# Order of the first groups' preparation in a fused attention and feed-forward kernel

**Profiler page.** The page is one execution under the profiler, slowest core; times in us unless marked ns, Lnnn a source line. Parts: engine busy times, 40 slices in busy tenths (PEclk is TensorE's granted clock), DMA queues, the critical chain, the costliest instruction groups (busy, mean ns, idle before and its releaser), DMA issues.

```text
span 248.4 us, 4379 instructions; the slowest of 8 cores (241.2 to 248.4 us)
## 1 busy us (share of the span) xinstructions
PE 224.4 (90%) x1484; PEld 147.0 (59%) x1484; DVE 162.7 (66%) x388; ACT 144.1 (58%) x250; POOL 114.0 (46%) x189
## 2 busy tenths in 40 slices
PE   6577999899899999998879799999999999879995
PEld 6443456454445554355756475766767576645985
DVE  4497379896888778353564965868668584725471
ACT  2143123276686646867159788796877869553052
POOL 6177913999930002810431045638264463821062
PEclk9798559999999999999999999999999999997999
DMA  6999101001001000000000402153452536240001
GB/s 153 260 262 329 58 3 42 0 0 45 1 13 33 0 3 0 3 0 3 0 1 0 84 3 42 10 77 26 60 37 50 44 52 80 18 27 0 3 0 42
DMA packets 9877, 11.58 MB, mean 47 GB/s; under 512 B 1408, under 2 KB 7168, under 8 KB 9728
## 3 DMA queue, kind: packets, MB, share of 16 engines
q1 hardware_dynamic: 9856, 11.31, 23.8%
HBM read 6.32 MB, written 0.26 MB: 26 GB/s over the span
## 4 chain that ended last, share of the span: by engine, by line
PE 68%; DVE 13%; ACT 6%; DMA 5%; issue 4%; SPq 2%; POOL 0%; DVEq 0%; ACTq 0%
PE bank L726 8%; PE bank L762 7%; PE bank L771 6%; PE bank L969 6%; PE bank L921 4%; DMA x_all<-in_x_all 4%; PE bank L955 4%; PE bank L732 3%; PE bank L957 3%; PE bank L996 3%; ACT b_k L1225 3%; PE bank L848 2%; PE bank L685 2%; SPq L409 2%; PE bank L938 2%
## 5 line engine op out<-in xcount | busy, mean ns | idle before, releaser
L1393 DVE TENSOR_REDUCE a_neg_max<-bank 128x1 f32<-128x512 f32 x64 | 42.4, 686 | 15.8 <-PE bank L726 15.4
L1172 ACT ACTIVATE a_probs<-bank 128x512 f32<-128x512 f32 x64 | 36.7, 600 | 20.6 <-PE bank L762 19.6
L582 POOL TENSOR_SCALAR_AFFINE_SELECT a_probs<-a_probs 128x256 f32<-128x256 f32 x32 | 13.7, 428 | 49.2 <-ACT a_probs L1244 46.5
L555 POOL TENSOR_TENSOR f_rstd<-f_var,minus_half 128x2 f32<-128x2 f32 x8 | 5.5, 704 | 50.4 <-DVE f_var L1440 50.4
L732 PE MATMUL bank<-a_select 128*128 128x256 f32 x108 | 21.5, 327 | 3.1 <-ACT a_select L1261 3.1
L955 PE MATMUL bank<-b_q,b_k 128*128 128x512 f32 (+1 forms) x64 | 22.6, 364 | 1.1 <-ACT a_probs L1244 0.6
L1512 DVE SCALAR_TENSOR_TENSOR b_k<-bank,later_consts,b_k 64x512 fp32r<-64x512 f32 x16 | 12.0, 748 | 16.1 <-ACT b_k L1225 16.0
L732 PEld LDWEIGHTS bank<-a_select 128*128 128x128 f32 x108 | 17.7, 217 | 8.1 <-issue 4.1
L1225 ACT ACTIVATE b_k<-bank,later_consts 64x512 fp32r<-64x512 f32 x32 | 21.9, 684 | 0.8
L921 PE MATMUL bank<-b_k,b_q 128*128 128x256 f32 (+1 forms) x64 | 19.3, 363 | 1.2 <-ACT b_k L1225 0.3
L957 PE MATMUL bank<-b_q,b_k 128*128 128x512 f32 (+1 forms) x64 | 20.0, 328 | 0.0
(11 more groups left out here) (191 smaller groups left out, 523.1 us busy)
## 6 DMA issues: line engine op xcount, KB each, us to landing
b_q<-b_q SPq DMA_DIRECT2D x8, 256.0 KB, 3.7
x_all<-in_x_all SPq DMA_DIRECT2D x3, 512.0 KB, 10.4
a_probs<-b_recip_den SPq DMA_DIRECT2D x48, 32.0 KB, 3.3
b_raw<-in_wqk_b SPq DMA_DIRECT2D x1, 1024.0 KB, 12.5
wide_consts<-in_wide SPq DMA_DIRECT2D x1, 704.0 KB, 12.6
first_consts<-in_first SPq DMA_DIRECT2D x1, 516.5 KB, 7.2
x_all<-in_x_all SPq DMA_DIRECT2D x2, 256.0 KB, 2.9
fc_q<-in_fc_q SPq DMA_DIRECT2D x2, 256.0 KB, 12.2
```

The source lines that it names most:

```text
L1172: nc.scalar.activation(PR[kt][:, p, :], score_bank(n)[:], ACT.Exp, scale=SCALE_A).then_inc(exp_done, 1)
L1393: nc.vector.tensor_reduce(NMW[g % 2][:, qt, 32 * p:32 * p + 1], pM[n % 3][:], AX.X, ALU.max, negate=True)\
```

**Timings so far.**

| | before |
|---|---|
| time, median of 2 | 250.77 us |
| time of the profiled execution | 250.21 us |
| span of its slowest core (core 7) | 248.4 us |
| spans of its 8 cores | 241.2 to 248.4 us |
| busy, TensorE | 224.4 us (90%), 1484 matmuls |
| busy, VectorE | 162.7 us (66%) |
| busy, ScalarE | 144.1 us (58%) |
| busy, GpSimd | 114.0 us (46%) |
| chain that ended last | TensorE 68%, VectorE 13%, ScalarE 6%, DMA 5%, issue 4% |

**Computes.**

```python
x = x + attn_a(layernorm(x))   # 8 batches, 512 tokens, width 128, 16 heads of 8, rotary q and k
x = x + ffn(layernorm(x))      # 128 -> 512 -> 128, silu, int32 weights dequantized
x = x + attn_b(layernorm(x))   # 16 heads of 64, causal
x = x + ffn(layernorm(x))

# attn_a, q, k, v of shape (1, B, H, N, 8)
attn = softmax(einsum('abhqd,abhkd->abhqk', q, k) * 8 ** -0.5)
out = einsum('abhqk,bhkd->abhqd', attn, v)
out = swapaxes(out, 1, 2).reshape(B, N, D) @ proj_w.T + proj_b
```

**Modification.** The constants come in two transfers, the first one ahead of the second batch. Everything that group 0 needs up to its stacks is written ahead of group 1's transpositions, and group 1's projection, rotation and selection stand in the loop. The keys of pairs 0 and 1 of group 0 are copied by ScalarE, and all maximum units read the padded keys over 128 rows, where the first six had read 32 rows. GpSimd clears the padded rows of groups 0 and 1 earlier and no longer makes group 1's low part, which VectorE makes. One more batch has its statistics in the loop. The fill matmuls change in number and place, and so do the steps and PSUM banks of the groups.

```diff
         pQK = [bank[4], bank[2], bank[7], bank[7]]
-        pV = [bank[4], bank[3], bank[7], bank[7]]
-        pSel = [(bank[7], bank[5]), (bank[2], bank[4]), (bank[7], bank[7]), (bank[7], bank[7])]
+        pV = [bank[4], bank[4], bank[7], bank[7]]
+        pSel = [(bank[7], bank[5]), (bank[3], bank[2]), (bank[7], bank[7]), (bank[7], bank[7])]
...
         STEPS = {
-            "turn_x0": {2: -10, 3: 7}, "turn_x1": {2: -9, 3: 9}, "project": {2: -7, 3: 11}, "rotate": {2: -6, 3: 12},
-            "project_v": {0: -19, 1: -13, 2: -5, 3: 13}, "turn_v": {0: -17, 1: -11, 2: -3, 3: 15},
-            "values": {0: -16, 1: -10, 2: -2, 3: 15},
-            "select_q": {1: -16, 2: 0, 3: 17}, "select_k": {1: -14, 2: 4, 3: 19},
+            "turn_x0": {2: -12, 3: 8}, "turn_x1": {2: -7, 3: 11},
+            "project": {1: -19, 2: -6, 3: 13},
+            "rotate": {1: -19, 2: -6, 3: 12},
+            "project_v": {0: -18, 1: -11, 2: -4, 3: 14},
+            "turn_v": {0: -13, 1: -8, 2: -2, 3: 15},
+            "values": {0: -13, 1: -6, 2: -2, 3: 14},
+            "select_q": {1: -16, 2: 0, 3: 17}, "select_k": {1: -12, 2: 4, 3: 20},
         }
-        LAST_STATISTICS = -AHEAD + 4
+        LAST_STATISTICS = -AHEAD
+        LATE_BATCHES = 3
...
-                for p in range(GP):
+                for p in range(GP) if g else (2, 3):
...
+            split = columns(FIRST, "sel_q").start
             load_batches(0, 1)
+            sp.dma_start(C1[:, 0:split], d["first"][:, 0:split]).then_inc(first_in, 16)
             load_batches(1, 1)
-            sp.dma_start(C1[:], d["first"]).then_inc(first_in, 16)
+            sp.dma_start(C1[:, split:], d["first"][:, split:]).then_inc(tables_in, 16)
...
+            pairs_zero(0)
             for g in range(NG):
                 nc.gpsimd.memset(VS[g][:], 0.0).then_inc(v_set, 1)
...
-            for b in range(2 * BPG):
+            for b in range(BPG):
+                root(b)
+            pool.wait_ge(xn_ready, BPG)
+            pairs_zero(1)
+            for b in range(BPG, 2 * BPG):
                 root(b)
             norm(1, range(1, BPG))
-            pairs_zero(0)
-            for b in range(2 * BPG, 3 * BPG):
-                root(b)
-            low_1()
+            root(2 * BPG)
+            root(2 * BPG + 1)
             norm(2)
-            pairs_zero(1)
...
-                if n < 6:
-
-                    pe.wait_ge(stacked, 2)
-                    rows = slice(32 * p, 32 * p + 32)
-                    q, k = QS[g][rows, tokens], KS[g][rows, :]
+                if n < 2 * TT:
+                    pe.wait_ge(pair_copied, p + 1)
                 else:
-                    pe.wait_ge(pairs_in, 16 * GP * (g + 1))
-                    q, k = QS[g][:, tokens], KP[g][p]
-                nc.tensor.matmul(pM[n % 3][:], q, k, start=True, stop=True).then_inc(max_filled, 1)
+                    pe.wait_ge(pairs_in, 16 * (GP * (g + 1) - 2))
+                nc.tensor.matmul(pM[n % 3][:], QS[g][:, tokens], KP[g][p], start=True, stop=True).then_inc(max_filled, 1)
...
-            warm_up(10)
+            warm_up(18)
             pe.wait_ge(first_in, 16)
-            keep_busy(4, pM[2])
             turn_x(0, 0)
-            keep_busy(2, pM[2])
+            warm_up(2)
             turn_x(0, 1)
-            keep_busy(4, pM[2])
+            warm_up(3)
             project(0)
-            keep_busy(8, pM[2])
-            turn_x(1, 0)
+            keep_busy(20, pM[2])
             select(0, 0)
             select(0, 1)
+            turn_x(1, 0)
+            keep_busy(6, pM[2])
             turn_x(1, 1)
-            project(1)
+            keep_busy(10, pM[2])
             for k in range(-AHEAD, LAST_STEP):
...
+            def copy_pair(p):
+
+                act.wait_ge(stacked, 2)
+                act.wait_ge(pairs_set, 1)
+                rows = slice(32 * p, 32 * p + 32)
+                nc.scalar.activation(KP[0][p][rows], KS[0][rows].bitcast(F32), ACT.Copy).then_inc(pair_copied, 1)
...
-            act.wait_ge(first_in, 16)
+            copy_xt(0, 0)
+            copy_xt(0, 1)
+            act.wait_ge(tables_in, 16)
...
-            copy_xt(0, 0)
-            copy_xt(0, 1)
             high(0)
+            less(0, 0)
+            less(0, 1)
             copy_xt(1, 0)
-            less(0, 0)
+            copy_pair(0)
+            copy_pair(1)
             copy_xt(1, 1)
-            less(0, 1)
-            high(1)
...
-            statistics_a(3)
-            dve.wait_ge(first_in, 16)
+            for t in range(TT - 1):
+                tile_statistics(3, t)
+            dve.wait_ge(tables_in, 16)
             rotate(0)
+            tile_statistics(3, TT - 1)
+            batch_variance(3)
+            low(0)
             norm_a(2)
-            low(0)
-            statistics_a(4)
+            for t in range(TT // 2):
+                tile_statistics(4, t)
             stack(0, 0)
-            for t in range(TT):
-                tile_statistics(5, t)
+            for t in range(TT // 2, TT):
+                tile_statistics(4, t)
             stack(0, 1)
-            batch_variance(5)
-            rotate(1)
+            batch_variance(4)
```

More of the change, by code:

```diff
@@ L241, in program @@
         first_in = sem("first_in")
+        tables_in = sem("tables_in")
         wide_in = sem("wide_in")
@@ L284, in program @@
         pairs_in = sem("a_pairs_in")
+        pair_copied = sem("a_pair_copied")
         max_filled = sem("a_max_filled")
@@ L441, in _ @@
         def _(pool):
[L442 to L446, removed]
             def root(b):
@@ L683, in project_v @@
                 pe.wait_ge(rot_done, u + 1)
+                if u == 1:
+                    pe.wait_ge(v_ready, 1)
                 for bl in range(BPG):
@@ L700, in select @@
                 pe.wait_ge(sel_copied, 1)
-                if u == 1 and qk == 1:
-                    pe.wait_ge(v_ready, 1)
-                elif u > 1 and qk == 0:
+                if u > 1 and qk == 0:
                     pe.wait_ge(v_ready, u + 1)
@@ L753, in score_unit @@
                     pe.wait_ge(stacked, 4)
-                    pe.wait_ge(v_ready, 2)
                 if n < UNITS - GP * TT + 2:
@@ L767, in pv @@
                 if kt == 0:
-                    pe.wait_ge(v_ready, g + 1)
+                    pe.wait_ge(v_ready, max(g + 1, 2))
                     wait(pe, ot_copied, g)
@@ L1350, in statistics_a, with norm_a @@
                 batch_variance(b)
-            def norm_a(b):
+            def norm_a(b, tiles=range(TT)):
                 u, bl = divmod(b, BPG)
                 dve.wait_ge(a_rstd_done, b + 1)
-                for t in range(TT):
+                for t in tiles:
                     last = nc.vector.tensor_scalar(XN[SET[u]][:, bl, t, :], XA[:, b, t, :], a_mv[:, b, t, 0:1],
                                                    a_rstd[:, b, t:t + 1], ALU.subtract, ALU.mult)
-                last.then_inc(xn_ready, 1)
+                if TT - 1 in tiles:
+                    last.then_inc(xn_ready, 1)
             def rotate(u):
@@ L1588, in _ @@
                     reduce_unit(k + AHEAD)
-                if 0 <= (t := k - LAST_STATISTICS) < BPG * TT:
-                    tile_statistics(B - BPG + t // TT, t % TT)
+                if 0 <= (t := k - LAST_STATISTICS) < LATE_BATCHES * TT:
+                    tile_statistics(B - LATE_BATCHES + t // TT, t % TT)
                     if t % TT == TT - 1:
-                        batch_variance(B - BPG + t // TT)
+                        batch_variance(B - LATE_BATCHES + t // TT)
                 if (u := unit_at(k, "rotate")) is not None:
```

**Estimate beforehand.** The prediction took TensorE at half clock on the slowest cores, between 20 and 45 us, as the bound. 250.8 - 7.2 gave about 243.6 us, the earlier start and VectorE's added work cancelling; predicted 243.8 us, range 240.5 to 250.5 us.

**After the run.** Change in run time: -3.3%.

The kernel after takes 240.68 us (median of 11 runs, 240.05 to 258.05); the kernel before, in the same rounds, 249.63 us (median of 10 runs, 247.92 to 263.05). The ratio is 0.9671, with a 95% interval of 0.9629 to 0.9714, so it is 3.3% faster. The medians are over all runs; the ratio leaves out runs in which one die ran longer at a lower clock. The forecast was 243.8 us, 3.1 us too high.

What follows compares the result with a forecast made beforehand.

Steps and rivals of the forecast that it cites:

- the clock is the bound, and the change lifts it: Between 20 and 45 us the slowest cores are bound by TensorE at half clock; full clock expected on most or all cores.
- The reason given: The clock falls when TensorE stands nearly idle ahead of the first maximum units, whose matmuls use only 32 rows.
- that term, 7.2 us: Clock gain between 20 and 45 us: slowest core, 248.4 us, comes to core 3's span, 241.2 us, taking off 7.2 us.
- the earlier start and VectorE's added work cancel: First maximum unit starts 1.5 to 2.5 us sooner; VectorE pays back in the loop with 0.75, about 0.7 and 1.4 us.
- nothing changes behind 60 us: Behind 60 us TensorE sets the pace, so the change alters nothing there.
- the start of the sum, 250.77 us: Time of the kernel before, taken as 250.8 us in the forecast, from which 7.2 us were subtracted.
- the clearing slowed the first stack by 1.2 us: Ahead of the first unit: the stack took 1.86 us beside the padded rows' clearing, about 0.7 elsewhere; moving it saves 1.2 us.
- The way to the other side: Clock still falls on at least one core; half-clock TensorE has more work; about 251 us. Chance of within 2%: 0.33.

**Why the prediction was right in direction and range, and three microseconds too high.**

**The main cause.** Before, five of the eight cores of the profiled execution ran their matmuls at half clock (0.50) for 14 to 20 us in a row between 19 and 40 us, and the slowest core sets the time; after, none did. This is worth about 5 of the 9 us, an estimate: the core spans at full clock (0.998 or more) have a median of 240.8 us before and 236.9 us after, so the other 3.9 us are gained at full clock too, by an earlier start and shorter stretches behind it.

In the new order two measures that cover for each other keep the clock: more matmuls of no use in the gaps ahead of the first maximum units, and first units of 128 rows and not 32. With both undone the kernel took 248.65 us, with only the rows undone 241.87 us, with only the later fill undone 242.27 us, with neither 240.68 us. So 8 us hang on the pair, and either one alone keeps 6 to 7 of them. That both undone give the time of the kernel before is a coincidence: seven of eight cores then lost the clock for 14 to 24 us, while cores at full clock still took only 236.8 to 237.4 us. In the old order there is a third way: with GpSimd's clearing of the padded rows moved to the start of its stream, and nothing else, the kernel took 246.85 us, and its profile had no fall of over 4 us between 20 and 35 us. How much of the change's effect on the clock is due to that move stays open.

**That the clock is the bound, and the change lifts it.** Right. The granted clock in the profiled execution after is 0.998 to 1.000 on all cores, and the stretch from first maximum unit to first exponential went from 26.0 to 21.3 us in the mean. The reason given was little work ahead of the first units and then units of 32 rows. In the new order both take part, and the runs show more than was said: few fills let the clock fall, and the rows decide how long it stays down. With 128 rows a fall lasted mostly 3 to 4 us, with 32 rows 14 to 24 us. In the old order more fill alone moved the fall to 27 to 31 us, behind a wait of the seventh unit for its padded keys (2.56 us for a DMA on one core), and the kernel took 246.19 us.

**The size of that term, 7.2 us.** It was too large: by the estimate above the clock cost about 5 us. The forecast took the difference between the slowest core, 248.4 us, and the fastest, 241.2 us, and placed it in that stretch. Only 4.7 us of it arose there (27.3 against 22.6 us); 1.5 us came earlier, from the later first unit, 0.6 us from the part from first to last exponential and 0.4 us from what follows. The fast core was no clean one either: it ran at 0.50 from 9 to 12 us, read its first units at 32 rows and dipped near its end. Its span is close to the 240.8 us of the old order at full clock, but that is not the floor of the new one.

**That the earlier start and VectorE's added work cancel.** This step failed: a gain stood at nothing that came to about 2.8 us. The first unit starts 1.5 us earlier in the mean, at the low edge of the 1.5 to 2.5 us of the forecast, but nothing is paid back: against the fast core of before the stretch behind it went from 22.6 to 21.3 us, although VectorE does a rotation, a low part and a batch's statistics more in it. Of this, 0.8 us are the rows: with 32 rows put back alone the stretch took 22.1 us, at full clock. VectorE had spare time there. On the fast core it waited 0.95, 0.17, 0.56, 0.18 and 0.30 us for maximum units between 23 and 29 us, and TensorE waited 0.87 us for the DMA of the padded keys ahead of the seventh unit; the forecast had priced neither wait. Which of them gave the remaining 0.5 us was not told apart.

**That nothing changes behind 60 us.** Failed. From first to last exponential the cores took 62.9 us before and 61.4 us after in the mean. With the last group's preparation steps put back alone it was 63.0 to 63.1 us on every core and the kernel took 241.93 us, 1.3 us more. The forecast said nothing of the moved steps, as TensorE sets the pace there; but TensorE works in order, and with the steps put back the values' projection stopped it for 0.75 us, waiting for a rotation.

**That the forecast came within 3.1 us** is in part luck. The clock term was some 2 us too large, which hid part of the 4.3 us that stood at nothing (1.5, 1.3 and 1.5 us). Another 1.1 us of the miss is the start of the sum, 250.77 us from two runs, where ten gave 249.63 us.

**That the clearing slowed the first stack by 1.2 us.** True on two of eight cores only, and by another way. What the clearing held up there was the small addition ahead of the stack, 2.19 us instead of 0.17; on five cores the stack ran beside the clearing in 0.69 us. On one more core the clearing held a normalization, 2.38 us instead of 0.34. Taking the clearing away alone moved the mean start by 0.4 us. The Trainium skill, "GPSIMD Engine Reference", section "1. Specifications", says that GpSimd shares its SBUF interfaces with VectorE and that the contention is with VectorE instructions in a 2-port mode or with two SBUF inputs. The trace agrees for the stack, which has one input in PSUM and was not held by itself; whether the addition ran in such a mode, no row here shows.

**The way to the other side,** that at least one core still loses its clock and the time stays at about 251 us, had its price wrong. In the profiled execution after no core lost it. In each of the other eleven executions at least one core had a mean clock of 0.993 or less, where in its span is not known; nine of these still took 240.05 to 242.76 us. With less fill the clock did fall on 7 of 8 cores and the kernel took 242.27 us, 1.6 us more, because with 128 rows it was back after 3 to 4 us on most.

**What to carry to other kernels.**

Look at the granted clock microsecond by microsecond and core by core: a fall costs by how long it lasts, and in this kernel the rows of the matmuls that follow set this as much as the gap ahead of it. When two measures guard against the same loss, undoing one at a time makes each look worth 1 to 2 us; undo both before saying what they are worth. And a fast core of the same run is a good witness for a cause, but not for what the new order can reach: cut the span at a few fixed events and price each part by itself. Afterwards, compare the spans of full-clock cores of both kernels, to see what the clock did not give.

**What the runs showed of the hardware.**

- Full busy time did not bring the clock back. In the new order with 32-row units and few fills, TensorE was busy for 4.00 of 4 us in three windows in a row (24 to 36 us), at 0.50; the clock rose only some 6 us after the first 128-row unit of the loop (32.42 us; at full pace by 39.61). The Trainium skill, "TensorE: Matmul & The Clock Gate", section "What's actually happening", says that "the default state is throttled, and activity releases the throttle". The trace agrees only in part: these 12 us of full busy time did not release it, and with 128 rows in place of 32 and all else alike most falls were over after 3 to 4 us.
- A 32-row matmul of 512 columns took twice the time of one with 128 rows at the same granted clock: start to start 0.43 us against 0.23 to 0.24, and as much for the two fills of 256 columns behind it. At 0.50 unit and fills together took 1.45 us against 0.86. The same page of the Trainium skill, "TensorE: Matmul & The Clock Gate", section "Why this matters for your kernels", says that a single matmul with K=32 takes the same time as with K=128. The runs differ from it where matmuls of 32 rows alternate with ones of 128, and there the measurement decides; none of 32 rows stood alone here.
- A VectorE addition of 128x4 elements took 2.19 us beside four GpSimd memsets on two cores, against 0.17 us elsewhere, and held the instruction behind it; on another core it took 0.35 us beside them; a VectorE normalization of 128x128 elements took up to 2.38 us beside them and 0.34 us elsewhere. An addition of 128x512 elements with one input in PSUM took its usual 0.69 us beside the same memsets.
